# Attention's probabilities made with keys in rows, from a second set of scores, in a decoder layer on one core

**Profiler page.** The page is one execution under the profiler, slowest core; times in us unless marked ns, Lnnn a source line. Parts: engine busy times, 40 slices in busy tenths (PEclk is TensorE's granted clock), DMA queues, the critical chain, the costliest instruction groups (busy, mean ns, idle before and its releaser), DMA issues.

```text
span 1520.7 us, 24323 instructions
## 1 busy us (share of the span) xinstructions
PE 1508.7 (99%) x8342; PEld 1104.4 (73%) x8342; DVE 669.8 (44%) x1435; ACT 664.4 (44%) x1373; POOL 355.5 (23%) x257
## 2 busy tenths in 40 slices
PE   8999999999999999999999999999999999999998
PEld 6888888888887888888888885544468844444786
DVE  5777777777774648622234464312110042121012
ACT  5787777777875333323234432311123322111332
POOL 6555454554662333444000000000000000000000
PEclk9999999999999999999999999999999999999999
DMA  8564563554753422233233331222212214222122
GB/s 268 144 160 142 131 178 108 148 163 110 190 173 140 166 83 86 94 125 108 65 97 91 87 92 46 84 81 72 80 62 73 87 56 152 69 83 83 54 71 97
DMA packets 68375, 167.12 MB, mean 110 GB/s; under 512 B 10064, under 2 KB 10832, under 8 KB 68304
## 3 DMA queue, kind: packets, MB, share of 16 engines
q1 hardware_dynamic: 67728, 165.13, 36.7%
q10 hardware_dynamic: 576, 1.05, 0.2%
HBM read 124.19 MB, written 8.39 MB: 87 GB/s over the span
## 4 chain that ended last, share of the span: by engine, by line
PE 95%; ACT 1%; POOL 1%; issue 1%; DVE 1%; DMA 0%; SPq 0%; DVEq 0%; POOLq 0%; ACTq 0%
PE bank L1722 25%; PE bank L646 18%; PE bank L1133 14%; PE bank L1766 12%; PE bank L1433 11%; PE bank L667 5%; PE bank L734 3%; PE bank L657 3%; PE bank L1778 1%; PE bank L607 1%; POOL w_lo L296 0%; PE bank L1451 0%; PE bank L699 0%; PE bank L712 0%; PE bank L1155 0%
## 5 line engine op out<-in xcount | busy, mean ns | idle before, releaser
L1722 PE MATMUL bank<-x2t_hi,gu 128*128 128x512 f16 x896 | 339.6, 379 | 0.0
L1722 PE MATMUL bank<-x2t_lo,gu 128*128 128x512 f16 x896 | 339.6, 379 | 0.0
L646 PE MATMUL bank<-t_hi,w_hi 128*128 128x512 f32 x408 | 174.8, 428 | 0.0
L1722 PEld LDWEIGHTS bank<-x2t_hi,gu 128*128 128x128 f16 x896 | 87.7, 98 | 105.5 <-issue 0.5
L1722 PEld LDWEIGHTS bank<-x2t_lo,gu 128*128 128x128 f16 x896 | 87.7, 98 | 105.1
L1766 PE MATMUL bank<-wd,h_hi 128*128 128x512 f32 x416 | 162.2, 390 | 0.0
L1766 PE MATMUL bank<-wd,h_lo 128*128 128x512 f32 x416 | 161.9, 389 | 0.0
L646 PE MATMUL bank<-t_lo,w_hi 128*128 128x512 f32 x408 | 160.9, 394 | 0.0
L296 POOL TENSOR_TENSOR w_lo<-w_raw,w_hi 128x1024 fp32r<-128x1024 f32 x52 | 125.1, 2406 | 152.2 <-ACT w_hi L355 152.2
L646 PE MATMUL bank<-t_hi,w_lo 128*128 128x512 f32 x408 | 160.3, 393 | 0.0
L1632 DVE SCALAR_TENSOR_TENSOR gated<-bank,gated 128x512 f32<-128x512 f32 x56 | 38.7, 692 | 245.3 <-PE bank L1722 245.3
(11 more groups left out here) (157 smaller groups left out, 2577.7 us busy)
## 6 DMA issues: line engine op xcount, KB each, us to landing
stack<-qk SPq DMA_DIRECT2D x256, 128.0 KB, 2.4
gu<-in_gate_up SPq DMA_DIRECT2D x56, 512.0 KB, 3.4
w_raw<-in_wqkv SPq DMA_DIRECT2D x46, 512.0 KB, 4.8
dw_raw<-in_dense SPq DMA_DIRECT2D x42, 512.0 KB, 3.5
ctx_raw<-in_ctx SPq DMA_DIRECT2D x64, 256.0 KB, 2.7
wd_raw<-in_down SPq DMA_DIRECT2D x56, 256.0 KB, 2.6
att_t_scratch<-att_t SPq DMA_DIRECT2D x16, 256.0 KB, 5.0
resid<-in_x SPq DMA_DIRECT2D x2, 2048.0 KB, 10.8
```

The costliest lines, as they stand in the source:

```text
L646: last = nc.tensor.matmul(proj[(par + kind) % 2][:, :], w_half[a][:, kind, c, :], x_half[b][:, batch, c, :], start=(n % (3 * C) == 0), sto ...
L1722: last = nc.tensor.matmul(bank[:, :], gu[:, p, g, c, :], x2t_half[half][:, b, c, :], start=(c == 0 and half == HI), stop=(c == C - 1 and h ...
```

**Timings so far.**

| quantity | value |
|---|---|
| device time, median of 3 | 1522.12 us |
| profiled execution: its own time, its span | 1522.48 us, 1520.7 us |
| busy over the span: TensorE, VectorE, ScalarE, GpSimd | 99%, 44%, 44%, 23% |
| busy in 210 to 260 us (attention): TensorE, VectorE, ScalarE, GpSimd | 50.00, 35.70, 38.61, 27.74 us |
| granted TensorE clock, mean | 0.999 of full speed |
| chain that ended last: TensorE's share | 95% |
| TensorE's named waits over the whole span, together | 5.6 us |

**Computes.**

```python
scores = jnp.einsum('bqhd,bkhd->bhqk', q, k) * scale
scores = scores + alibi[None, :, None, :]      # slope of the head x position of the key
scores = jnp.where(causal[None, None, :, :], scores, jnp.float32(-1000000000.0))
attn = jax.nn.softmax(scores, axis=-1)
out = jnp.einsum('bhqk,bkhd->bqhd', attn, v).reshape(B, S, D)
```

**Modification.** The scores are made twice. The first set, with queries in rows, serves for the row maxima alone and is no longer kept for the exponents. The maxima of two heads are turned by TensorE, split into a high and a low half, and put by SyncE into two rows of the stack. The stack's 32 rows that held the product of the two low parts now hold these maxima and a staircase that makes far masked entries very negative. A second set of score matmuls, over the whole stack and with keys in rows, then gives scores less the maximum, and ScalarE makes the exponents from them with a bias that depends on the key. GpSimd sets what lies over the diagonal to zero, ScalarE and VectorE take the fp16 halves, and the turns of probabilities are gone. The sums come from a column of ones beside V. The pipeline has one step more at its end. The diff, cut to its core:

```diff
-PROB_UP = 2.0 ** 15
+PROB_UP = 15.0 * math.log(2.0)
+TURNED = ((0,), (1, 3), (2,))
+ROWS = 3 * HD
+VW = HD + 2
...
-        for s in range(UNITS - 2, UNITS + 2):
+        for s in range(UNITS - 2, UNITS + 3):
...
 # SyncE
+        def place_m(u, unit_par, pair):
+            wait(sp, m_done, u * 2 + pair + 1)
+            for half in (HI, LO):
+                for n in range(2):
+                    row = ROWS + half
+                    target = stack[row:row + 1, unit_par, 2 * pair + n, 0, :]
+                    source = m_half[half][TB * n:TB * n + TB, pair, :]
+                    sp.dma_start(target.bitcast(fp32), source.bitcast(fp32)).then_inc(m_placed[pair], 16)
...
-                    for r in range(4):
+                    wait(sp, t_scored, ((s - 2) * HG + j + 1) * 3)
+                    for r, (a, b) in enumerate(((0, 2), (0, 3), (1, 2))):
...
 # GpSimd
+        def mask(h, slot):
+            pool.wait_ge(exp_done, h * 3 + 3)
+            pool.sem_inc(masking, 1)
+            blocks = prob_t[:, slot, :].rearrange("p (a c) -> p a c", c=2 * P)[:, 0:5:2, 0:P]
+            nc.gpsimd.affine_select(blocks, blocks, [[0, 3], [1, P]], ALU.is_ge, 0.0, base=0, channel_multiplier=-1)
+            alone = prob_t[:, slot, KEYS_AT[3]:KEYS_AT[3] + P]
+            nc.gpsimd.affine_select(alone, alone, [[1, P]], ALU.is_ge, 0.0, base=0,
+                                    channel_multiplier=-1).then_inc(masked, 1)
...
 # ScalarE, in a step: the half of the head before, then the exponents of this one
+                    act.wait_ge(masked, h + 1)
+                    wait(act, o_done, h - 1)
+                    nc.scalar.activation(pt_half[HI][:, j % 2, :], prob_t[:, j % 2, :], ACT.Copy).then_inc(p_hi_done, 1)
...
+        def exp_piece(h, slot, k):
+            act.wait_ge(t_scored, h * 3 + k + 1)
...
+                last = nc.scalar.activation(prob_t[:, slot, lo:lo + width], t_score[k][:, lo - first:lo - first + width],
+                                            ACT.Exp, bias=exp_bias[:, bass.ds(h + i * HEADS, 1)], scale=scale)
...
 # VectorE, in a step: bias pieces 0 and 1, the sums over V's parts, then this, then bias piece 2
+        def p_lo(h, slot):
+            dve.wait_ge(p_hi_done, h + 1)
+            nc.vector.tensor_tensor(pt_half[LO][:, slot, :], prob_t[:, slot, :], pt_half[HI][:, slot, :],
+                                    ALU.subtract).then_inc(p_done, 1)
...
 # TensorE
-        def flip_piece(h, slot, k):
...
-            for col in range(lo, hi, P):
-                last = nc.tensor.transpose(flip[k][:, col - lo:col - lo + P], probs[:, slot, col:col + P], ident)
-            last.then_inc(flipped, 1)
+        def turned_piece(h, j, unit_par, k):
+            wait(pe, exp_done, h * 3 + (1 if k == 2 else 0))
+            base = KEYS_AT[TURNED[k][0]]
+            for i in TURNED[k]:
+                first, width = KEYS_AT[i] - base, T - P * i
+                last = nc.tensor.matmul(t_score[k][:, first:first + width], stack[:, unit_par, j, 1, P * i:P * i + P],
+                                        stack[:, unit_par, j, 0, P * i:T], start=True, stop=True)
+            last.then_inc(t_scored, 1)
+
+        def flip_m(u, pair):
+            pe.wait_ge(biased, (u * HG + 2 * pair + 2) * 3)
+            wait(pe, exp_done, (u * HG + 2 * pair - 1) * 3)
+            nc.tensor.transpose(m_row, top[:, pair, :, :].rearrange("p h b -> p (h b)"), ident).then_inc(m_flipped, 1)
...
+                a, b, c, d = (4, 2, 2, 4) if isinstance(s, int) and s == UNITS + 1 else (6, 3, 3, 6)
```

More of the change, by code:

```diff
@@ L24 @@
 import collections
+import math
 B, T, D = 2, 512, 1024
@@ L43 @@
 ALIBI_MAX = 8
-PROB_UP = 2.0 ** 15
+PROB_UP = 15.0 * math.log(2.0)
 FP16_UP = 1024.0
 PIECES = ((3,), (2, 0), (1,))
[L50 to L56, removed]
+BLOCK_AT = {3: 0, 2: 0, 0: 3 * P, 1: 0}
+TURNED = ((0,), (1, 3), (2,))
+KEYS_AT = {0: 0, 1: BANK, 3: BANK + 3 * P, 2: 2 * BANK}
+HEAD_COLS = 2 * BANK + 2 * P
+ROWS = 3 * HD
+STRETCH, FAR = 20, -1e30
 HI, LO = 0, 1
@@ L157, in attention @@
     biased = sem("biased")
-    top_done = sem("top_done")
+    rows_done = sem("rows_done")
+    stack_ready = sem("stack_ready")
+    tables_flipped = sem("tables_flipped")
+    key_pos_done = sem("key_pos_done")
+    tables_done = sem("tables_done")
+    v_ones = sem("v_ones")
+    m_flipped = sem("m_flipped")
+    m_hi_done = sem("m_hi_done")
+    m_done = sem("m_done")
+    m_placed = [sem(f"m_placed{pair}") for pair in range(2)]
+    t_scored = sem("t_scored")
     exp_done = sem("exp_done")
-    flipped = sem("flipped")
-    pt_hi_done = sem("pt_hi_done")
-    pt_done = sem("pt_done")
+    masking = sem("masking")
+    masked = sem("masked")
+    p_hi_done = sem("prob_hi_done")
+    p_done = sem("prob_done")
     o_done = sem("o_done")
@@ L256, in step @@
                 if s == UNITS - 2:
-                    sp.wait_ge(att_stored, 16 * (s - 2))
+                    sp.wait_ge(att_stored, 16 * (s - 3))
                     dense_fetch.load_vectors(sp)
@@ L263, in step @@
                     load_x(n)
+                sp.wait_ge(rows_done, 6)
+                for n in range(2 * HG):
+                    sp.dma_start(stack[ROWS:P, n // HG, n % HG, :, :].bitcast(fp32),
+                                 prob_t[ROWS:P, 0, 0:2 * T].rearrange("p (n t) -> p n t", n=2)).then_inc(stack_ready, 16)
+                sp.wait_ge(stack_ready, 16 * 2 * HG)
+            if has(s, -2):
+                place_m(s - 2, par, 1)
             if works(s, 1):
                 load_w(s + 1, V)
+            if has(s, -1):
+                place_m(s - 1, 1 - par, 0)
             if has(s, 0):
                 wait(sp, qk_done, s * 2 + 2)
-                wait(sp, scored, (s - 1) * HG * 3)
                 for j in range(HG):
-                    for r in range(4):
-                        a, b = r // 2, 2 + r % 2
+                    wait(sp, t_scored, ((s - 2) * HG + j + 1) * 3)
+                    for r, (a, b) in enumerate(((0, 2), (0, 3), (1, 2))):
                         rows, to = slice(HD * j, HD * j + HD), slice(HD * r, HD * r + HD)
@@ L278, in step @@
                 load_w(s + 2, K)
-            if isinstance(s, int) and s == UNITS + 1:
-                sp.wait_ge(att_stored, 16 * (UNITS - 1))
+            if isinstance(s, int) and s == UNITS + 2:
+                sp.wait_ge(biased, 3 * HEADS)
                 sp.wait_ge(x_done, 3 * C)
@@ L285, in step @@
                 dense_fetch.start(sp)
-            if has(s, -2):
-                wait(sp, att_t_done, s - 1)
-                target = dram["att_t"][bass.ds(s - 2, 1), :, :].rearrange("a p n -> p (a n)")
+            if has(s, -3):
+                wait(sp, att_t_done, s - 2)
+                target = dram["att_t"][bass.ds(s - 3, 1), :, :].rearrange("a p n -> p (a n)")
                 sp.dma_start(target, att_t[:, :]).then_inc(att_stored, 16)
@@ L309, in make_bias @@
                                     consts[:, TRI:TRI + P], ALU.add).then_inc(bias_done, 1)
[L311 to L318, removed]
+        def mask(h, slot):
[6 more added lines that the diff above has]
+                                    channel_multiplier=-1).then_inc(masked, 1)
+        turned_q, turned_k = (prob_t[ROWS:P, 0, T * n:T * n + T] for n in range(2))
+        nc.gpsimd.memset(turned_q, 1.0).then_inc(rows_done, 1)
+        nc.gpsimd.memset(turned_k, FAR).then_inc(rows_done, 1)
+        pool.wait_ge(rows_done, 2)
+        nc.gpsimd.affine_select(turned_q, turned_q, [[1, T]], ALU.is_ge, 0.0, base=2 * STRETCH,
+                                channel_multiplier=-STRETCH).then_inc(rows_done, 1)
+        nc.gpsimd.affine_select(turned_k, turned_k, [[1, T]], ALU.is_ge, 0.0, base=STRETCH,
+                                channel_multiplier=-STRETCH).then_inc(rows_done, 1)
+        pool.wait_ge(rows_done, 4)
+        nc.gpsimd.affine_select(turned_q, turned_q, [[-1, T]], ALU.is_ge, 0.0, base=-STRETCH - 1,
+                                channel_multiplier=STRETCH).then_inc(rows_done, 1)
+        nc.gpsimd.memset(prob_t[ROWS:ROWS + 2, 0, T:2 * T], -1.0).then_inc(rows_done, 1)
+        pool.wait_ge(rows_done, 6)
         for n in range(2 * len(FIRST_CHUNKS)):
@@ L328, in step @@
         def step(s, par, batch):
[L329 to L346, removed]
+            for j in range(HG):
+                if j == 1 and has(s, -1):
+                    pool.wait_ge(v_second_done, s)
+                    nc.gpsimd.tensor_tensor(v[:, 1 - par, :, :, 2, 0:HD], v_rest[:, :, :, :],
+                                            v[:, 1 - par, :, :, 1, 0:HD], ALU.subtract).then_inc(v_done, 1)
+                if j < 3 and has(s, -1):
+                    make_bias((s - 1) * HG + j + 1, (j + 1) % 2)
+                if j == 3 and has(s, 0):
+                    make_bias(s * HG, 0)
+                if j == 0 and works(s, 0) and not (isinstance(s, int) and s == 0):
+                    split_w(s, V)
+                if j == 2 and works(s, 1):
```

(241 more changed lines are left out.)

136 lines of the change are left out of this document (80 added, 56 removed).

**After the run.** Change in run time: +1.4%.

The kernel after takes 1544.39 us (median of four runs, 1541.95 to 1545.44) against 1522.26 us before: a ratio of 1.0142, 95% interval [1.0125, 1.016], about 22 us slower. The page of the kernel after: the span, the engines' busy time and instructions, and TensorE's busy tenths and granted clock in 40 slices.

A forecast was written before the change was run, and what follows sets the result against it. Attention was taken as bound by TensorE's own queue per head. Saving 13 us, less 3 us of new waits and 2 us at the end, gave 8 us; predicted 1513 us, range 1504 to 1526.

The forecast's parts named there:

- TensorE's own work: TensorE's queue per head in attention: ten turns traded for turned scores, net 0.21 us less, 13 us over 64 heads.
- Values: Value matmuls on TensorE: six columns in a hundred added, 0.05 us on top of 0.73 us.
- the turn of maxima: One added TensorE turn per two heads, estimated at 0.08 us a head.
- three turned scores and a projection: TensorE's turned scores, sized by three old score matmuls and one projection: 0.83 us; saving 0.34 us a head against the turns.
- The chain exponents, mask, high half, low half: Rival in attention: chain longer than a head, TensorE waits 0.5 us per head, 32 us in all, 1541 us; slower 0.16.
- The 0.2 us of wait a unit: New TensorE waits on the chain from last turned score to values, about 0.2 us per four-head unit; 3 us in the sum.
- The subtraction of 1,280 elements: VectorE's low half of the exponents: 2.4 us, against 1.8 us for the three pieces it replaces.
- The ends: End of attention: pipeline one unit longer, with fewer projections to hide the chain, 2 us more.

**Why the prediction was wrong.**

The forecast was 1513 us, 9 us faster than before (its sum gives 8 us); the kernel became 22 us slower, 1544.4 us.

**The main cause** is not in the turned scores at all. The same change also moved eight splits of reloaded blocks, in steps 14 and 15 of attention, from two each in front of the third and fourth head to one in front of each head. The first of them asks for a block whose load SyncE issues only some 10 us later. ScalarE works through its queue in order, so for 13.5 us it did nothing, and the high half of the maxima, the exponents and the probabilities' halves stood behind. TensorE, whose turned scores need the maxima, waited 11.9 us, then 8.7 us in the next step. With these splits moved alone, the kernel before takes 1546.3 instead of 1523.0 us. With them put back alone, the changed kernel takes 1532.4 us. The rest lay behind them in SyncE's queue, where the placement of the maxima stood after a wait of 4.3 us for a store and the loads of the blocks: with the placement ahead of these as well, the changed kernel takes 1523.2 us, even with before. (The Trainium skill, "TensorE: Matmul & The Clock Gate", under "Architectural detail: the array is 16× 32×32, not 1× 128×128", says that the queues of ScalarE and VectorE are strict first in, first out, while TensorE's may pull weight loads ahead. The trace agrees for ScalarE, with 13.5 us in which operations that do not need the block stayed behind the one that does.)

**The step that failed** is the list of what the change does. The sum held the turns, the scores, the values, the new chain of exponents and a longer end; it had no term for the reordered splits, which is to put them at nothing, though the full change holds them. By themselves they cost the kernel before 23.2 us. Before, the first of them stood two heads later in ScalarE's queue and shows no wait: its load was issued at 397.3 us, and it began at 400.1 us. Nor had the sum a term for SyncE's order, in which the new placement stands.

**TensorE's own work: right, and somewhat larger than forecast.** I expected 0.21 us less per head, 13 us in 64 heads. An undisturbed unit of four heads went from 27.7 to 26.6 us, 0.28 us a head with its waits. The eleven steps in the middle gained 10.8 us in all, with one wait of 1.6 us for a placement of maxima among them. Values cost 0.04 us more per head, as expected (0.05); the turn of maxima cost 0.03 us per pair of heads, not the 0.16 us that 0.08 us a head makes; three turned scores and a projection took 0.75 us, where I had taken the 0.83 us of the old scores.

**The chain exponents, mask, high half, low half: the wrong worry.** I made it the strongest way to a slower kernel, with 0.5 us of wait in each head and 1541 us in all. The time came out close to that, for another reason. TensorE's waits on exponents are 5.6 us in 17 waits, none above 0.6 us, and the values' matmuls and weight loads had 0.6 us of idle time before them for the low halves, in 2 waits. The 0.2 us of wait a unit that the sum held, 3 us in all, was about right: in the middle of attention, from 62 to 356 us, TensorE waited 3.5 us for exponents, and the 1.6 us for that placement. The subtraction of 1,280 elements took 1.63 us, not 2.4: I scaled it from one of 512 elements with other types of operands.

**The ends: mis-sized.** I gave 2 us to the longer pipeline. From the turn of V in step 16 to the next stage it is 4.8 us (44.9 to 49.7 us): TensorE is busy there for 2.7 us more (47.2 against 44.5 us) and idle for 2.1 us more. No experiment changed it; how much of it another order would give back was not tried. The start, for which I had no term, lost 6.7 us, some 2 us of which differ between executions of the same start: SyncE waited 6.9 us for eight copies of constant rows before it placed the first maxima, and TensorE waited 4.1 us for those. With the copies issued one step earlier, and the two other orders put right, the kernel takes 1518.5 us, 0.3% under the kernel before.

So the idea was worth about 11 us in the middle of attention, paid about as much at its two ends, and the 22 us that decided the measurement came from a reordered table of splits and its place against SyncE's loads.

**What to carry to other kernels.**

When a diff moves an operation to an earlier place in an engine's queue, find what it waits for and when that is issued: a split that had no idle time in front of it two heads later waited 13.5 us here, and everything behind it on the engine paid, whether it needed the data or not. A new small transfer on the critical path (here four of 2 KB each with maxima) inherits every wait that stands before it in its issuing queue; place it ahead of waits for stores and bulk loads. And check start and end steps on their own: the middle of this pipeline gained in every unit while the kernel lost.

**What the hardware showed that I had not expected.**

- A long wait cost more than itself. With the splits put back and SyncE's order left, one wait of 6.8 us stayed, and the granted clock was 0.85 on average from 390 to 420 us; with SyncE's order put right too, that wait was gone, the clock in the same stretch was 1.00, and the kernel took 9.2 us less (1532.4 to 1523.2 us). The 2.4 us beyond the wait fit the lower clock; that they are all due to it is not shown. In the changed kernel itself the clock was 1.00 up to the wait of 11.9 us, 0.50 around its end and 0.74 in the 6 us after.
- GpSimd's masking was cheap. From 60 to 430 us the select over 384 columns took 557 ns and the one over 128 columns 288 ns, both less than its addition of 128 columns in the same kernel (701 ns; 472 ns before). That addition and the subtraction over 1,024 columns (2.41 us before, 2.94 us after) became slower with the change, though their operands are the same; what slows them was not tried.
- VectorE's subtraction of 1,280 elements with an fp32 and an fp16 operand and an fp16 result took 1.63 us, 1.27 ns an element, against 1.86 ns in the fp32 subtraction of 512 elements (950 ns).
